# Wider FFN items, one-bank PSUM work slots and more buffers in a fused attention and FFN block

### What is the reference?

```python
x = x + layernorm(attn(layernorm(x)))        # 16 heads of 32, compressed k, q and v
x = x + layernorm(ffn(layernorm(x)))

# attn
c_kv, c_q = x @ W_dkv + b_dkv, x @ W_dq + b_dq                 # 128 wide
v = c_kv @ W_uv + b_uv
q = rotary(c_q @ W_qr + b_qr)                                  # 32 a head, all of it rotary
k = rotary(x @ W_kr + b_kr)
out = softmax(q @ k.T / sqrt(32)) @ v @ W_o + b_o

# ffn, INTER = 2048
x = fwht(x * SU_ug) / 64
h = silu(x @ W_gate.T * s_gate) * (x @ W_up.T * s_up)
y = fwht(h * SU_dp) / 64 @ W_down.T * s_down
```

### What does the change do?

An FFN item becomes 256 tokens by 128 hidden units: gate and up are 12 matmuls of 256 columns each, and down is 3 matmuls for each of two token tiles, into two PSUM banks. The down weights come in pieces of 256 KB (512 KB before) into four buffers (two before). The two-bank work slots become three slots of one bank; every step that filled two banks becomes two steps (`smax`, `st`, `proj`, `v`) with activations and reductions of 512 columns. The probabilities have three buffers (two before). Gate's first item of a pair of tiles waits for both tiles' transposes, and down's first for both tiles' read-out. All step lists are written anew; one line of TensorE's is shown.

```diff
 U_PER_G = 2 * T
+PB = 3
 NU = NG * U_PER_G
-NF = T * NJ // 2
+NF = T // 2 * NJ
+WB = 4
 
 
...
+        st.12@1 st.13@1 st.14@1 gate.3 up.3 down.0 st.15@1 st.16@1 down.1 gate.4 up.4 gate.5 up.5 st.17@1 av.6@1
+        av.7@1 st.18@1 st.19@1 st.20@1 down.2 gate.6 st.21@1 smax.2.0@1 up.6 gate.7 smax.2.1@1 smax.2.2@1 av.8@1
...
-SLOT = {s: int(s in UPPER) for _, s in ITEMS}
+SLOT = {s: 1 if s in MIDDLE else 2 if s in UPPER else 0 for _, s in ITEMS}
...
-        down_dram = nc.dram_tensor("down_mid", (NJ // 2, P, 4 * D), F16, kind="Internal").ap()
+        down_dram = nc.dram_tensor("down_mid", (NJ, P, 2 * D), F16, kind="Internal").ap()
...
-        ra = sb("ra", [P, 2, 512], F32)
-        rb = sb("rb", [P, 2, 512], F32)
+        ra = sb("ra", [P, 512], F32)
+        rb = sb("rb", [P, 512], F32)
...
-        pr = sb("pr", [P, 2, 2, HG, HALF], F16)
+        pr = sb("pr", [P, PB, 2, HG, HALF], F16)
...
-        wr = room[:, 0:2048].bitcast(F16).rearrange("p (k j w n) -> p k j w n", k=2, j=2, w=2)
+        wr = room[:, 0:2048].bitcast(F16).rearrange("p (k w n) -> p k w n", k=WB, w=2)
...
-        work = [ps[:, 0:2, :], ps[:, 2:4, :]]
-        work16 = [ps16[:, 0:2, :], ps16[:, 2:4, :]]
+        work = [ps[:, k, :] for k in range(3)]
         o_acc, den_acc = ps[:, 4, 0:HALF], ps[:, 4, HALF:2 * HALF]
         ffn_ps = [ps[:, 5, :], ps[:, 6, :]]
-        down_ps = ps[:, 7, :]
+        down_ps = [ps[:, 7, :], ps[:, 3, :]]
...
+        def p_buf(b, U):
+
+            return (NU * b + U) % PB
...
             def wl(b, i):
-                if first(b) and i < 2:
+                if first(b) and i < WB:
                     sp.wait_ge(q_filled, 48)
                     for k in range(2):
                         sp.wait_ge(put[k], 16 * 8)
                 else:
-                    sp.wait_ge(*down_done.at(b, i - 2))
-                sp.dma_start(wr[:, i % 2], down_dram[i % (NJ // 2)].rearrange("p (j w n) -> p j w n", j=2, w=2)).then_inc(
-                    w_in[i % 2].sem, 16)
+                    sp.wait_ge(*down_done.at(b, i - WB))
+                sp.dma_start(wr[:, i % WB], down_dram[i % NJ].rearrange("p (w n) -> p w n", w=2)).then_inc(
+                    w_in[i % WB].sem, 16)
 
...
                 if t == 0:
-                    sp.wait_ge(*pj_filled.at(b - 1, NG - 1))
+                    sp.wait_ge(*pj_filled.at(b - 1, 2 * NG - 2))
...
             def ln2(b, t):
-                sp.wait_ge(*f_filled.at(b - 1, (t + 1) * NJ // 2 - 1))
+                sp.wait_ge(*f_filled.at(b - 1, (t // 2 + 1) * NJ - 1))
...
             def smax(b, g, n):
                 k = slot(b, ("smax", g, n))
-                h, tp = divmod(n, 2)
+                h, t = divmod(n, T)
                 if n == 0:
                     pe.wait_ge(*k_in.at(b, 16 * g + 15))
                     pe.wait_ge(*q_in.at(b, 32 * g + 15))
-                for i in range(2):
-                    t = 2 * tp + i
-                    mm = nc.tensor.matmul(work[k][:, i, :], qT[0:STACK, g % 2, t, h, :], kT[0:STACK, g % 2, :, h, :],
-                                          start=True, stop=True)
-                mm.then_inc(sm_filled.sem, 1)
-
-            def st(b, U):
-                k = slot(b, ("st", U))
+                nc.tensor.matmul(work[k], qT[0:STACK, g % 2, t, h, :], kT[0:STACK, g % 2, :, h, :],
+                                 start=True, stop=True).then_inc(sm_filled.sem, 1)
+
+            def st(b, V):
+                k = slot(b, ("st", V))
+                U, j = divmod(V, 2)
                 g, u = divmod(U, 2 * T)
                 qh, kt = divmod(u, T)
                 if u == 0:
                     pe.wait_ge(*q_in.at(b, 32 * g + 31))
-                for j in range(2):
-                    for hh in range(2):
-                        mm = nc.tensor.matmul(work[k][:, j, hh * HALF:(hh + 1) * HALF], kT[:, g % 2, kt, 2 * j + hh, :],
-                                              qT[:, g % 2, 2 * qh:2 * qh + 2, 2 * j + hh, :], start=True, stop=True)
+                for hh in range(2):
+                    mm = nc.tensor.matmul(work[k][:, hh * HALF:(hh + 1) * HALF], kT[:, g % 2, kt, 2 * j + hh, :],
+                                          qT[:, g % 2, 2 * qh:2 * qh + 2, 2 * j + hh, :], start=True, stop=True)
                 mm.then_inc(st_filled.sem, 1)
...
             def product(i, half, weights, chunks):
-                t, jj = divmod(i, NJ // 2)
-                for jx in range(2):
-                    j = 2 * jj + jx
-                    col = half * HALF + jx * P
-                    for kt in range(KT):
-                        for n, (pw, px) in enumerate(PASSES):
-                            mm = nc.tensor.matmul(ffn_ps[i % 2][:, col:col + P], weights[:, chunks[j // 4], kt, pw, j % 4 * P:(j % 4 + 1) * P],
-                                                  x2T[:, px, kt, t * P:(t + 1) * P],
-                                                  start=kt == n == 0, stop=kt == KT - 1 and n == 2)
+                tp, j = divmod(i, NJ)
+                for kt in range(KT):
+                    for n, (pw, px) in enumerate(PASSES):
+                        mm = nc.tensor.matmul(ffn_ps[i % 2][:, half * HALF:(half + 1) * HALF],
+                                              weights[:, chunks[j // 4], kt, pw, j % 4 * P:(j % 4 + 1) * P],
+                                              x2T[:, px, kt, tp * HALF:(tp + 1) * HALF],
+                                              start=kt == n == 0, stop=kt == KT - 1 and n == 2)
                 return mm
 
             def gate(b, i):
-                if i % (NJ // 2) == 0:
-                    pe.wait_ge(*ln2_in.at(b, 16 * (i // (NJ // 2)) + 15))
+                if i % NJ == 0:
+                    pe.wait_ge(*ln2_in.at(b, 32 * (i // NJ) + 31))
                 pe.wait_ge(*f_freed.at(b, i - 2))
                 if first(b):
                     pe.wait_ge(q_done, 48)
...
                 product(i, 1, up_w, range(4)).then_inc(f_filled.sem, 1)
 
             def down(b, i):
-                t, jj = divmod(i, NJ // 2)
+                tp, j = divmod(i, NJ)
                 pe.wait_ge(*h_lo.at(b, i))
-                pe.wait_ge(*w_in[i % 2].at(b, 16 * (i // 2) + 15))
-                if jj == 0:
-                    pe.wait_ge(*d_freed.at(b, t - 1))
-                for jx in range(2):
+                pe.wait_ge(*w_in[i % WB].at(b, 16 * (i // WB) + 15))
+                if j == 0:
+                    pe.wait_ge(*d_freed.at(b, 2 * tp - 1))
+                for t in range(2):
                     for n, (ph, pw) in enumerate(PASSES):
-                        mm = nc.tensor.matmul(down_ps, hid[:, i % 2, ph, jx * P:(jx + 1) * P], wr[:, i % 2, jx, pw, :],
-                                              start=jj == jx == n == 0, stop=jj == NJ // 2 - 1 and jx == 1 and n == 2)
+                        mm = nc.tensor.matmul(down_ps[t], hid[:, i % 2, ph, t * P:(t + 1) * P], wr[:, i % WB, pw, :],
+                                              start=j == n == 0, stop=j == NJ - 1 and n == 2)
                 mm.then_inc(down_done.sem, 1)
...
-            def exp(b, U):
-                k = SLOT["st", U]
-                sc.wait_ge(*st_filled.at(b, U))
+            def exp(b, V):
+                k = SLOT["st", V]
+                U, j = divmod(V, 2)
+                sc.wait_ge(*st_filled.at(b, V))
                 if first(b) and U < 2:
                     sc.wait_ge(a_rows, 2)
-                sc.wait_ge(*av_done.at(b, U - 2))
-                nc.scalar.activation(pr[:, U % 2, 0].rearrange("p (j h) q -> p j (h q)", j=2), work[k], ACT.Exp,
+                sc.wait_ge(*av_done.at(b, U - PB))
+                nc.scalar.activation(pr[:, p_buf(b, U), 0, 2 * j:2 * j + 2, :].rearrange("p h q -> p (h q)"), work[k], ACT.Exp,
                                      scale=exp_scale[:, 0:1]).then_inc(p_hi.sem, 1)
 
             def exq(b, U):
-                k = SLOT["st", U]
+                k = SLOT["st", 2 * U + 1]
                 sc.wait_ge(*p_low.at(b, U - 1))
-                nc.scalar.activation(p32[:], work[k][:, 1, :], ACT.Exp, scale=exp_scale[:, 0:1]).then_inc(p_right.sem, 1)
+                nc.scalar.activation(p32[:], work[k], ACT.Exp, scale=exp_scale[:, 0:1]).then_inc(p_right.sem, 1)
 
             def exr(b, U):
-                k = SLOT["st", U]
-                sc.wait_ge(*p_hi.at(b, U))
-                nc.scalar.activation(work[k][:, 0, :], work[k][:, 0, :], ACT.Exp, scale=exp_scale[:, 0:1]).then_inc(p_left.sem, 1)
+                k = SLOT["st", 2 * U]
+                sc.wait_ge(*p_hi.at(b, 2 * U))
+                nc.scalar.activation(work[k], work[k], ACT.Exp, scale=exp_scale[:, 0:1]).then_inc(p_left.sem, 1)
...
             def smax(b, g, n):
                 k = SLOT["smax", g, n]
-                h, tp = divmod(n, 2)
-                dve.wait_ge(*sm_filled.at(b, 8 * g + n))
+                h, t = divmod(n, T)
+                dve.wait_ge(*sm_filled.at(b, HG * T * g + n))
                 if n == 0:
```

(109 more changed lines are left out.)

366 lines of the change are left out of this document (176 added, 190 removed), and 6 rows, old and new, of tables (MIDDLE, UPPER).

### What did one profiled run look like?

The page is one execution under the profiler, slowest core; times in us unless marked ns, Lnnn a source line. Parts: engine busy times, 40 slices in busy tenths (PEclk is TensorE's granted clock), DMA queues, the critical chain, the costliest instruction groups (busy, mean ns, idle before and its releaser), DMA issues.

```text
span 1947.8 us, 56765 instructions
## 1 busy us (share of the span) xinstructions
PE 1853.1 (95%) x24392; PEld 1371.0 (70%) x24392; DVE 1233.0 (63%) x2141; ACT 1087.2 (56%) x1731; POOL 936.4 (48%) x958
## 2 busy tenths in 40 slices
PE   3689989999999999999999999999999999999998
PEld 1366555777777776778677777777687877777786
DVE  7887666766677566766676667766676666654322
ACT  3566998565556564565556454655555555554222
POOL 3634554454455444644555445544555545434322
PEclk9899999999999999999999999999999999999999
DMA  8835423565456454665566544646566546543544
GB/s 242 255 108 148 126 56 82 137 163 142 131 129 180 115 131 129 174 159 129 149 159 164 126 126 135 169 123 149 140 164 154 136 131 146 149 126 125 172 149 147
DMA packets 353050, 281.06 MB, mean 144 GB/s; under 512 B 285216, under 2 KB 286496, under 8 KB 351776
## 3 DMA queue, kind: packets, MB, share of 16 engines
q1 hardware_dynamic: 343536, 265.83, 52.0%
q10 hardware_dynamic: 9264, 11.61, 2.1%
HBM read 189.30 MB, written 20.98 MB: 108 GB/s over the span
## 4 chain that ended last, share of the span: by engine, by line
PE 69%; DMA 7%; SPq 5%; ACT 5%; DVE 5%; POOL 5%; issue 3%; POOLq 0%; ACTq 0%; DVEq 0%
PE ps L855 26%; PE ps L879 12%; PE ps L797 5%; PE ps L785 5%; PE ps L809 4%; PE ps L825 4%; DMA qT<-tok 3%; PE ps L844 3%; PE ps L699 3%; SPq L605 3%; PE ps L830 2%; PE ps L751 2%; ACT pr L1029 2%; POOL pr L1450 1%; DMA xa<-in_x 1%
## 5 line engine op out<-in xcount | busy, mean ns | idle before, releaser
L1450 POOL TENSOR_TENSOR pr<-p,pr 128x512 f16<-128x512 f32 x256 | 296.9, 1160 | 329.2 <-ACT p L1035 329.2
L1029 ACT ACTIVATE pr<-ps,exp_scale 128x1024 f16<-128x1024 f32 x256 | 284.9, 1113 | 238.4 <-PE ps L809 174.9
L855 PE MATMUL ps<-x2T,gate_w 128*128 128x128 f16 x6144 | 385.0, 219 | 0.0
L855 PE MATMUL ps<-x2T,up_w 128*128 128x128 f16 x6144 | 385.0, 219 | 0.0
L855 PEld LDWEIGHTS ps<-x2T,gate_w 128*128 128x128 f16 x6144 | 359.6, 98 | 30.9 <-DVE room L1386 2.8
L855 PEld LDWEIGHTS ps<-x2T,up_w 128*128 128x128 f16 x6144 | 358.1, 98 | 23.5 <-issue 1.7
L1339 DVE TENSOR_REDUCE mx<-ps 128x2 f32<-128x1024 f32 x256 | 309.5, 1222 | 101.8 <-PE ps L797 100.6
L879 PE MATMUL ps<-room 128*128 128x512 f16 x1536 | 365.8, 379 | 6.0 <-DMA room<-down_mid 3.4
L1353 DVE TENSOR_TENSOR pr<-ps,pr 128x512 f16<-128x512 f32 x256 | 176.1, 688 | 297.4 <-ACT ps L1040 297.1
L1478 POOL TENSOR_TENSOR room<-room 128x256 f16<-128x256 f32 x256 | 171.9, 677 | 295.2 <-ACT room L1065 295.1
L879 PEld LDWEIGHTS ps<-room 128*128 128x128 f16 x1536 | 142.7, 98 | 161.1 <-issue 14.3
(11 more groups left out here) (191 smaller groups left out, 2414.9 us busy)
## 6 DMA issues: line engine op xcount, KB each, us to landing
room<-down_mid SPq DMA_DIRECT2D x256, 512.0 KB, 4.0
xr<-in_x SPq DMA_DIRECT2D x34, 256.0 KB, 3.9
y_mid<-xr SPq DMA_DIRECT2D x32, 256.0 KB, 4.1
room<-y_mid ACTq DMA_DIRECT2D x32, 256.0 KB, 3.4
xa<-in_x SPq DMA_DIRECT2D x30, 256.0 KB, 5.5
out<-room SPq DMA_DIRECT2D x24, 256.0 KB, 4.2
x2T<-in_W_gate SPq DMA_DIRECT2D x5, 1024.0 KB, 7.6
gate_w<-in_W_down SPq DMA_DIRECT2D x4, 1024.0 KB, 7.3
```

Source lines behind the costliest of these rows:

```text
L855: mm = nc.tensor.matmul(ffn_ps[i % 2][:, col:col + P], weights[:, chunks[j // 4], kt, pw, j % 4 * P:(j % 4 + 1) * P], x2T[:, px, kt, t * P ...
L1029: nc.scalar.activation(pr[:, U % 2, 0].rearrange("p (j h) q -> p j (h q)", j=2), work[k], ACT.Exp, scale=exp_scale[:, 0:1]).then_inc(p_hi. ...
L1450: nc.gpsimd.tensor_tensor(lo, p32[:], hi, ALU.subtract).then_inc(p_low.sem, 1)
```

### How long did it take before?

| | before |
|---|---|
| median of 3 runs | 1959.06 us (1955.82 to 1959.67) |
| the profiled execution's own time | 1949.62 us |
| its span | 1947.8 us |
| TensorE busy (matmul) | 1853.1 us, 95% |
| TensorE weight loads | 1371.0 us, 70% |
| VectorE busy | 1233.0 us, 63% |
| ScalarE busy | 1087.2 us, 56% |
| GpSimd busy | 936.4 us, 48% |
| DMA traffic | 281.06 MB, 144 GB/s |
| mean granted TensorE clock | 0.993 of full speed |

### Did it help?

The kernel now needs 0.55% less time.

The kernel after takes 1948.95 us (median of 4 runs, 1946.86 to 1950.21) against 1959.37 us before (4 runs, 1955.82 to 1963.22): a ratio of 0.9945 with a 95% interval of 0.9924 to 0.9967, some 10 us faster. The execution profiled took 1946.86 us, its span is 1944.8 us.

What follows compares the result with a forecast made beforehand. TensorE was taken as the bound (busy 238.87 of 240 us in a steady stretch). Gate and up's 13 to 20 us gained, 8 us charged for starts and a few us back gave about 14 us less: 1945 us, range 1915 to 1975.

Steps and rivals of the forecast that it cites:

- wide gate and up matmuls: Gate and up on TensorE: half as many matmuls, 256 columns wide, save 13 us over 256 items, or 20 us.
- Added item starts: Row maxima, scores, projections and values on TensorE: 560 more item starts at 0.01 to 0.02 us each, 8 us.
- smoother release: Three work slots and three probability buffers keep at least the present slack for the units, gaining a few us.
- Traffic: Down matmuls: weight traffic is halved, but TensorE hardly waited for it; no gain was counted.
- ScalarE's extra 67 us: Exponentials split from 1024 into 512 columns: about 0.26 us more per unit, 67 us in all, fitting ScalarE's idle time.
- The way to the other side: Each of 560 added starts costs TensorE 0.09 us: 50 us against 13 gained, ending at 1996 us; slower overall had 0.26.

### Why was the prediction right, and where its sum was off?

The forecast was 1945 us, 14 us less than before; measured were 1948.95 us, 10 us less.

**The main cause: wide gate and up matmuls.** With gate and up alone put back to 24 matmuls of 128 columns an item, and all else of the change kept, the kernel took 1969.86 us in place of 1948.95: 21 us, twice the whole gain, and slower than the kernel before (ratio 1.0073, 1.0049 to 1.0096). The mechanism is what was foreseen. TensorE is full in the steady rounds (238.28 of 240 us), the columns are the same, and each matmul carries a small fixed cost: from start to start 24 of 128 columns take 1.34 us (55.8 ns each), 12 of 256 take 1.31 (109 ns), 6 of 512 take 1.30 (217 ns), at a granted clock of 1.00, which is the 2.4 GHz level. Two narrow ones are thus some 2.4 ns dearer than one wide one. The Trainium skill ("TensorE: Matmul & The Clock Gate", section "Back-to-back issue gap") gives columns over 2.4 GHz plus 2.5 ns as the gap of an isolated matmul, that is 55.8, 109.2 and 215.8 ns. For a sustained stream of weight loads and matmuls the same section of the Trainium skill gives about 81 ns at 128 columns and 131 ns at 512. These streams, in which every matmul has its own weight load, agree with the first and not with the second, and the measurement decides.

**Its size.** The forecast took 109 ns for 256 columns from a line through the two other widths and got 13 us, 20 at most. TensorE's time after the start-up round was added up by kind of work, each matmul charged up to the start of the next: gate and up went from 693.6 us to 677.5, 16 us. Put back to narrow, the work from the first gate matmul to the end took 19 us more (1601.7 against 1582.5): 16.5 in gate and up, and nearly 3 in the scores. The term was a little too small.

**Added item starts against smoother release.** The forecast charged 8 us for 560 more item starts and counted "a few us" back for more buffers. Its net of 14 us follows from 13 gained only if the few are 9, and from 20 only if they are 2; it did not say which. In the steady rounds row maxima and scores cost 203.6 us in place of 196.4, 7 us more; the products of probabilities and values fell from 140.5 to 134.1 and the output projection from 81.6 to 78.6, 9 us less. Both sizes were about right, and they cancel: with narrow matmuls the new kernel takes 1601.7 us over this stretch, the old one 1599.9 and 1602.4 in two traces.

The reason given for the 8 us was not right. The forecast had read 0.09 us on top of four score matmuls (0.53 us from start to start) as the possible cost of a start. In the trace after, four score matmuls followed by a down product take 0.43 us, so the start of the next item costs nothing there; the 0.09 us belong to the step from a score matmul to the products with the values. What the 7 us are is waits. Behind row maxima and scores TensorE's next matmul starts more than 0.16 us late 19 times, 11 us in all, against once and 1.5 us before; steps to the products with the values are fewer (52 for 81) and give some 2.6 us back. The largest group, 5.7 us of idle time in 7 waits, is behind VectorE's rotary products, which read a projection out of a work slot.

The 9 us given back are for the most part waits too, ahead of what follows these products, about half of it ahead of a down product: TensorE's idle time before down fell from 6.0 us, 3.4 of them for the weights' landing, to 0.2. Which of the buffers, the third slot and the new lists removed them was not tried.

**Traffic.** The forecast held that the halved weight traffic buys nothing, since TensorE hardly waited for it. With the bytes put back (265.85 MB on the main queue, 265.83 before) the kernel took 1949.44 us, 0.5 us more.

**The step that failed: the start-up round.** The forecast argued from steady rows alone, and held that ScalarE's extra 67 us fit "into its idle time". In the first round, the start-up, where the raw weights are prepared beside the first sequence's attention, there is little of it: ScalarE was busy 131.03 of 140 us between 200 and 340 us. Here the change loses time. From the first score matmul to the first gate matmul TensorE does the same 2434 matmuls; they took 243.5 and 244.7 us in the two traces of the kernel before and 258.1 after (258.3 to 261.4 in three more traces of kernels with the same lists in this round: with the weight traffic doubled, ScalarE relieved, or gate and up narrow). That is 13 to 15 us lost, against 17 to 20 gained afterwards (1582.5 us in place of 1599.9 and 1602.4). The medians differ by 10 us, more than these two leave; in the second trace of before the stretch ahead of the first score matmul was 3 us longer as well (107.3 us against 104.2), for a reason that no run shows.

So the total came within 4 us of the forecast partly by luck: the steady rounds gained more than the 14 us that were summed, and a loss that was not in the sum took the excess away and more.

**What the start-up round loses it to** is only partly known. ScalarE's added time looked like the answer: cut in two in the kernel before, the exponentials alone cost it 8 us (1965.43 against 1957.58). But in that run's trace no more than 5 us of it lie between the first score and the first gate matmul. And in the new kernel, with some 8 us taken off ScalarE in the first sequence, the time stayed at 1948.61 us and the first gate matmul at 363.9 (362.3 in the kernel after); so there it is not what binds. What the trace shows is holes: between 200 and 340 us TensorE was busy 122.08 us, against 131.06 and 130.73 in the two traces of before. Of these 9 us, 6.5 are one hole at 240 to 260 us (12.35 of 20 us busy, against 18.85 before), behind VectorE's writes of the row maxima, which GpSimd's long subtractions held up. Moving those subtractions away cured the writes and cost 7 us (1955.96), because TensorE then waited 8.7 us for the subtractions themselves. The new order of the first round, with its smaller steps, is the remaining suspect; beyond that one move no other order was tried.

**The way to the other side** that was named, 0.09 us for each added start and 50 us in all, did not come, since a start does not cost that: all that row maxima and scores took more was 7 us.

### What carries over to other kernels?

Where TensorE is full, fewer and wider matmuls over the same columns save some 2.4 ns for each one less: small, but here it had to pay for everything else that the wider item needed. A change that cuts steps smaller should be priced in each stage, and first of all in the start-up round, where the engine that is idle on average may be full. An excess read between two instructions belongs to that pair: before it is charged to something else, look for the same instruction in front of another one. Undoing one part of a bundled change tells its worth: here the gain of the part was twice the gain of the whole.

### What did the runs show of the hardware?

Two VectorE instructions on 128 by 16 elements lasted 1.85 and 4.02 us while GpSimd ran subtractions of 128 by 2048 from SBUF, and ended within 0.1 us of them; with those subtractions elsewhere they lasted 0.21 and 0.23 us. In the kernel before, the first of these lasted 2.77 us beside such a subtraction, at another place. The Trainium skill ("SBUF — State Buffer", section "SBUF: two separate sides") tells of one pair of ports that VectorE and GpSimd share as "an exclusive lock, not a bandwidth split", held for the whole instruction by whichever starts first; of VectorE's instructions it names those in a two-port mode and those with two inputs in SBUF. The trace agrees for the second write, which reads two operands in SBUF, and for the wait until the end; which mode the first write ran in, no run shows. VectorE's two reductions from PSUM, 1.29 us together beside the first subtraction, were not held up (683 ns each on average).

In TensorE's hole at 240 to 260 us of the kernel after it was busy 12.35 of 20 us and the granted clock was 0.83 of full speed, so part of the stretch ran at the 1.2 GHz level; in the stretches on both sides it was 1.00. Behind TensorE's 6.0 us of idle time eight matmuls of 512 columns took 3.57 us; the eight before it had taken 1.89.
